# Exchanging the picture axes of q on GpSimd and storing position rows by head, channel and kind

### Which function is being tuned?

```python
x = x + _L0_conv_ref(_ln_c(x), ...)
t = _to_tokens(x)
t = t + _L0_ffn_ref(_ln_t(t), ...)
x = _from_tokens(t, x)
x = x + _L1_conv_ref(_ln_c(x), ...)        # attention, below
...
t = t + _L1_ffn_ref(_ln_t(t), ...)

def _L1_conv_ref(x, qkv_w, qkv_b, proj_w, proj_b, rel_pos_h, rel_pos_w):
    ...
    q, k, v = (qkv[0], qkv[1], qkv[2])
    r_q = q.reshape(b * nH, h, w, hd)
    rel_h = jnp.einsum('bhwc,hkc->bhwk', r_q, Rh)
    rel_w = jnp.einsum('bhwc,wkc->bhwk', r_q, Rw)
    attn_bias = (rel_h[:, :, :, :, None] + rel_w[:, :, :, None, :]).reshape(b * nH, hw, hw)
    attn = jnp.einsum('bqd,bkd->bqk', q, k) * scale + attn_bias
    attn = jax.nn.softmax(attn, axis=-1)
    out = jnp.einsum('bqk,bkd->bqd', attn, v)
    ...
```

### What was edited?

GpSimd copies the two parts (high and low) of q into a new tile `turned` with the picture's axes exchanged, 8 copies of 128x512 f16 a group, and the position units of d = 1 read it with unit stride instead of q with a stride of 16 elements; TensorE waits for the copies before unit 14. Position rows go to DRAM ordered by head, channel and kind, in 4 transfers a group instead of 32, without the 4 unused heads of the second block, and are read in 1 transfer a picture instead of 2. SyncE writes q and k of every group ahead of reading the first pictures' operands, which moves into the last two groups. The additions of proj_b and two norms of GpSimd are spread over the groups, the rounding of wproj moves ahead of the groups, and a few semaphores are merged (left out here).

```diff
@@ -37,7 +37,8 @@
 
 IN_BANK = (0, 1, 2, 3, 0, 1, 2, 0, 1, 3, 0, 1, 2, 3, 0, 1, 2, 3)
 IN_BACK = [next(d for d in range(1, UNITS) if IN_BANK[j - d] == IN_BANK[j]) for j in range(UNITS)]
-QK_OUT, REL_OUT = 16 * QK, 16 * 2 * TH
+QK_OUT, REL_OUT = 16 * QK, 16 * 2
+REL_KINDS = 4
 
 QK_PLACE, REL_PLACE = 2 * QK * QN // (2 * 2 * PX), 2 * 2 * QN // (2 * 2 * PX)
 QROWS = 7 * HD
...
@@ -294,6 +295,7 @@
         rel = over("inputs", "rel", [P, 2, 2, 2, QN], F16)
         prob = late("prob", [P, HEADS, 2 * PX])
         where["late"] = where["inputs"]
+        turned = over("inputs", "turned", [P, 2, 2, QN], F16)
         Zs = late("Zs", [P, 3, PX])
         oinv = late("oinv", [P, 2, HEADS])
         on = late("on", [P, 2, HEADS, HD])
...
@@ -370,6 +372,7 @@
         n_stats, n_mv, n_steps, n_shift = sem("n_stats"), sem("n_mv"), sem("n_norm_steps"), sem("n_shift")
         n_norm, n_pb, n_tp, n_hi, n_lo = sem("n_norm"), sem("n_proj_b_added"), sem("n_transposed"), sem("n_high"), sem("n_low")
         i_filled, i_hi, i_drained = sem("in_filled"), sem("in_high"), sem("in_drained")
+        q_turned = sem("q_turned")
         qk_out, rel_out = sem("qk_written"), [sem(f"rel_written{d}") for d in range(2)]
 
         operands = [sem(f"operands_loaded{i}") for i in range(RING)]
...
@@ -454,70 +457,70 @@
             load(projs[0:REST, 1, :], a["proj_w"][P:C, :], late_in)
             load(projs[REST:P, 1, :], a["proj_w"][P:C, :], late_in)
 
-            load(stage[:, 0, :], a["qkv"][0:P, :], stage_in[0])
-            load(stage[0:REST, 1, :], a["qkv"][P:C, :], stage_in[1])
-            load(stage[REST:P, 1, :], a["qkv"][P:C, :], stage_in[1])
+            load(stage[:, 0, :], a["qkv"][0:P, :], qkv_in)
+            load(stage[0:REST, 1, :], a["qkv"][P:C, :], qkv_in)
+            load(stage[REST:P, 1, :], a["qkv"][P:C, :], qkv_in)
 
             sp.wait_ge(f_res, FFN_DONE)
             for i in range(RING):
-                load(ka[KROWS:SROWS, i, :, :], a["k_rows"], k_const)
-
-            def rel_rows(m):
-
-                return qk_rows[m, 2 * HD:6 * HD, :, :].rearrange("r h x -> (r h) x").rearrange("(h k c) x -> h k c x", h=TH, c=HD)
-
-            def write_inputs(it, last=False):
-
-                def write(m, src, done):
-
-                    dst = qk_rows[m, 0:2 * HD, :, bass.ds(it * QN, QN)]
-                    load(dst.rearrange("(k c) h x -> (c h) k x", k=2), src, done)
+                load(ka[KROWS:QROWS, i, :, :], a["k_rows"][0:REL_KINDS * HD, :, :].rearrange("(k c) h x -> c k (h x)", c=HD), k_const)
+                load(ka[QROWS:SROWS, i, :, :], a["k_rows"][REL_KINDS * HD:, :, :], k_const)
+
+            rows = qk_rows.rearrange("m r h x -> (m r h) x")
+            rel_base = QK * 2 * P
+
+            def head_rows(m):
+
+                return rows[m * 2 * P:(m + 1) * 2 * P, :].rearrange("(r h) x -> r h x", h=TH)
+
+            def write_heads(it):
 
                 sp.wait_ge(i_drained, it * UNITS + QK_UNITS + QK)
                 for m in range(QK):
-                    write(m, qk[:, :, m, :], qk_out)
-                if last:
+                    dst = head_rows(m)[:, :, bass.ds(it * QN, QN)]
+                    load(dst.rearrange("(k c) h x -> (c h) k x", k=2), qk[:, :, m, :], qk_out)
+
+            def write_rel(it, d):
+
+                sp.wait_ge(i_drained, it * UNITS + REL_UNIT + 4 * d + 4)
+                for m in range(2):
+                    count = min(HEADS - m * TH, TH) * HD
+                    first = rel_base + m * P * REL_KINDS
+                    dst = rows[first:first + count * REL_KINDS, :].rearrange("(p k) x -> p k x", k=REL_KINDS)
+                    load(dst[:, 2 * d:2 * d + 2, bass.ds(it * QN, QN)], rel[0:count, d, :, m, :], rel_out[d])
+
+            def load_operands(b, o):
+
+                def heads(buf, row, kinds, first):
+
+                    for m in range(first // TH, (first + HEADS - 1) // TH + 1):
+                        begin, end = max(first, m * TH), min(first + HEADS, (m + 1) * TH)
+                        load(buf[row * HD:(row + kinds) * HD, o, begin - first:end - first, :],
+                             head_rows(m)[0:kinds * HD, begin - m * TH:end - m * TH, bass.ds(b * PX, PX)], operands[o])
+
+                heads(qa, 0, 1, 0)
+                heads(qa, 1, 2, 0)
+                q = REL_KINDS * HD
+                load(qa[KROWS:QROWS, o, :, :],
+                     rows[rel_base:rel_base + HEADS * q, bass.ds(b * PX, PX)].rearrange("(h q) x -> q h x", q=q), operands[o])
+                heads(ka, 0, 2, HEADS)
+                heads(ka, 2, 1, HEADS)
+
+            def load_maxima(b, o):
+
+                load(qa[QROWS:SROWS, o, :, :], negm[:, :].unsqueeze(1).broadcast_to([HEADS, HEADS, PX]), m_row)
+
+            for it in range(B // QB):
+                write_heads(it)
+                if it == B // QB - 2:
+                    load_operands(0, 0)
+                if it == B // QB - 1:
                     sp.wait_ge(z_drained, 1)
                     load_maxima(0, 0)
                 for d in range(2):
-                    sp.wait_ge(i_drained, it * UNITS + REL_UNIT + 4 * d + 4)
-                    for m in range(2):
-                        for h in range(TH):
-                            load(rel_rows(m)[h, 2 * d:2 * d + 2, :, bass.ds(it * QN, QN)].rearrange("k c x -> c k x"),
-                                 rel[h * HD:(h + 1) * HD, d, :, m, :], rel_out[d])
-
-            def load_operands(b, o):
-
-                def heads(buf, row, kinds, first):
-
-                    for m in range(first // TH, (first + HEADS - 1) // TH + 1):
-                        begin, end = max(first, m * TH), min(first + HEADS, (m + 1) * TH)
-                        load(buf[row * HD:(row + kinds) * HD, o, begin - first:end - first, :],
-                             qk_rows[m, 0:kinds * HD, begin - m * TH:end - m * TH, bass.ds(b * PX, PX)], operands[o])
-
-                heads(qa, 0, 1, 0)
-                heads(qa, 1, 2, 0)
-                for m in range((HEADS - 1) // TH + 1):
-                    count = min(HEADS - m * TH, TH)
-                    load(qa[KROWS:QROWS, o, m * TH:m * TH + count, :],
-                         rel_rows(m)[0:count, :, :, bass.ds(b * PX, PX)].rearrange("h k c x -> (k c) h x"), operands[o])
-                heads(ka, 0, 2, HEADS)
-                heads(ka, 2, 1, HEADS)
-
-            def load_maxima(b, o):
-
-                load(qa[QROWS:SROWS, o, :, :], negm[:, :].unsqueeze(1).broadcast_to([HEADS, HEADS, PX]), m_row)
-
-            for it in range(RING - 1):
-                write_inputs(it)
-
-            for b in range(RING - 1):
-                load_operands(b, b)
-
-            for it in range(RING - 1, B // QB):
-                write_inputs(it, it == B // QB - 1)
-                if it == RING - 1:
-                    load_operands(RING - 1, RING - 1)
+                    write_rel(it, d)
+                    if it == B // QB - 2:
+                        load_operands(1 + d, 1 + d)
 
             def step(b, o, ahead):
                 if ahead > 1 and not (isinstance(b, int) and b == 0):
...
@@ -687,8 +690,6 @@
                     next_norm(it * 2 + u, u)
             gp.wait_ge(f_hq, 2 * CHUNKS)
             gp.memset(V[:, :, :, HD:HD + 1], 1.0).then_inc(v_set, 1)
-            for n in range(CHUNKS - 2, CHUNKS):
-                next_norm(n, 0)
             gp.wait_ge(late_in, LATE)
 
             def add_proj_b(n):
...
@@ -698,12 +699,31 @@
                 gp.tensor_tensor(x[:, bass.ds(n * CT, CT), :], x[:, bass.ds(n * CT, CT), :],
                                  proj_b[:, :].unsqueeze(1).broadcast_to([P, CT, C]), ALU.add).then_inc(n_pb, 1)
 
-            add_proj_b(0)
-            with gp.Fori(1, CHUNKS, 1) as n:
-                add_proj_b(n)
+            def turn_queries(it, u):
+
+                if it:
+                    gp.wait_ge(i_filled, it * UNITS)
+                gp.wait_ge(i_drained, it * UNITS + QK_UNITS * u + 2)
+                for m in range(2):
+                    for k in range(2):
+                        images = slice(u * CN, (u + 1) * CN)
+                        last = gp.tensor_copy(turned[:, k, m, images].rearrange("p (b w h) -> p b w h", w=IMG, h=IMG),
+                                              qk[:, k, m, images].rearrange("p (b h w) -> p b w h", w=IMG, h=IMG))
+                last.then_inc(q_turned, 1)
 
             gp.wait_ge(w_hi, 2)
             gp.tensor_tensor(wproj[:, 1:4:2, :], projs[:, :, :], wproj[:, 0:4:2, :], ALU.subtract).then_inc(w_lo, 1)
+            add_proj_b(0)
+            add_proj_b(1)
+            for it in range(B // QB):
+                if 0 < it < B // QB - 1:
+                    next_norm(it + CHUNKS - 3, 0)
+                turn_queries(it, 0)
+                turn_queries(it, 1)
+                if it:
+                    add_proj_b(2 * it)
+                    add_proj_b(2 * it + 1)
+
 
             gp.wait_ge(i_drained, UNITS * (B // QB) - (UNITS - REL_UNIT))
...
```

(59 more changed lines are left out.)

### What did one profiled run look like?

How to read it: one execution, slowest core, us unless ns; L and a number is a source line. 1 busy time by engine, 2 the same in 40 slices (tenths; PEclk the granted TensorE clock), 3 DMA queues, 4 the chain that set the end, 5 groups by cost and what they waited for, 6 DMA issues and landing times.

```text
span 784.5 us, 17532 instructions
## 1 busy us (share of the span) xinstructions
PE 730.7 (93%) x6083; PEld 469.8 (60%) x6083; DVE 513.5 (65%) x1286; ACT 454.6 (58%) x812; POOL 280.2 (36%) x388
## 2 busy tenths in 40 slices
PE   7999676899999979999999999999999999999997
PEld 4787354587796745555555545656565656565664
DVE  6889699866548558888888746454545454546453
ACT  6765799656443457676776664444444444444452
POOL 6437256200171235343241013333434343434332
PEclk9898799988779699999999999999999999999999
DMA  8500000066676644444344000000000000000000
GB/s 237 119 2 1 0 1 0 1 178 164 111 206 168 165 114 131 114 120 112 93 123 103 14 1 1 2 22 1 21 1 20 0 20 0 20 0 20 0 21 21
DMA packets 60995, 48.04 MB, mean 61 GB/s; under 512 B 8135, under 2 KB 51975, under 8 KB 60939
## 3 DMA queue, kind: packets, MB, share of 16 engines
q1 hardware_dynamic: 59124, 43.10, 21.7%
q0 software_dynamic: 1824, 4.33, 2.0%
HBM read 28.40 MB, written 17.83 MB: 59 GB/s over the span
## 4 chain that ended last, share of the span: by engine, by line
PE 62%; DVE 15%; ACT 6%; DMA 6%; issue 6%; SPq 4%; POOL 1%; DVEq 1%; ACTq 0%; POOLq 0%
PE S L1933 12%; PE Z L1965 8%; PE S L1807 7%; PE S L1965 5%; PE S L1726 4%; PE Z L1847 4%; DMA qa<-negm 4%; SPq L411 4%; PE T L1752 3%; PE S L1835 3%; DVE xn L1160 2%; PE Z L1726 2%; PE S L1623 2%; PE S L1858 1%; PE Z L1835 1%
## 5 line engine op out<-in xcount | busy, mean ns | idle before, releaser
L766 POOL TENSOR_TENSOR hl<-hf,hh 128x512 f16<-128x512 f32 x96 | 111.0, 1156 | 208.1 <-ACT hh L1537 208.1
L1049 DVE TENSOR_REDUCE mx<-T 128x2 f32<-128x512 f32 x192 | 128.3, 688 | 34.4 <-PE T L1752 33.1
L1537 ACT ACTIVATE hh<-hf 128x512 f16<-128x512 f32 x96 | 60.5, 630 | 81.5 <-DVE hf L1251 81.5
L1933 PE MATMUL S<-wdown,hh 128*128 128x192 f16 x744 | 86.9, 246 | 0.0
L1500 ACT ACTIVATE prob<-S 128x512 f32<-128x512 f32 x128 | 71.2, 590 | 22.8 <-PE S L1835 19.2
L1965 PE MATMUL S<-T,wgu 128*128 128x512 f16 x336 | 79.4, 379 | 0.2
L1965 PE MATMUL Z<-T,wgu 128*128 128x512 f16 x336 | 79.5, 379 | 0.0
L1752 PE MATMUL T<-ka,qa 112*128 112x256 f16 x384 | 76.1, 280 | 2.9 <-DVE mx L1049 1.5
L1251 DVE TENSOR_TENSOR hf<-Z,sg 128x512 f32<-128x512 f32 x48 | 33.0, 687 | 66.1 <-ACT sg L1533 65.8
L1933 PEld LDWEIGHTS S<-wdown,hh 128*128 128x128 f16 x744 | 63.1, 98 | 10.0 <-issue 5.9
L1251 DVE TENSOR_TENSOR hf<-S,sg 128x512 f32<-128x512 f32 x48 | 33.1, 690 | 50.9 <-ACT sg L1533 50.9
(11 more groups left out here) (284 smaller groups left out, 1420.9 us busy)
## 6 DMA issues: line engine op xcount, KB each, us to landing
qk_rows<-rel SPq DMA_DIRECT2D x128, 64.0 KB, 2.0
qk_rows<-qk SPq DMA_DIRECT2D x12, 512.0 KB, 4.8
qa<-qk_rows SPq DMA_DIRECT2D x32, 128.0 KB, 3.0
qa<-qk_rows SPq DMA_DIRECT2D x16, 256.0 KB, 3.6
x<-in_x SPq DMA_DIRECT2D x8, 384.0 KB, 5.4
out<-x SPq DMA_DIRECT2D x7, 384.0 KB, 2.6
qa<-qk_rows SPq DMA_DIRECT2D x32, 64.0 KB, 2.6
ka<-qk_rows SPq DMA_DIRECT2D x32, 64.0 KB, 2.9
```

Of the source, the lines that this page charges most:

```text
L766: gp.tensor_tensor(hl[:, e % 2, m, :], hf[:, m, :], hh[:, e % 2, m, :], ALU.subtract).then_inc(h_lo, 1)
L1049: dve.tensor_reduce(mx[:, o, :, h], m_ring[h % 2].rearrange("p (t k) -> p t k", t=2), AX.X, ALU.max).then_inc(m_drained, 1)
L1537: act.activation(hh[:, e % 2, m, :], hf[:, m, :], ACT.Copy).then_inc(h_hi, 1)
L1933: last = pe.matmul(d_bank[half][:, t * C:(t + 1) * C], h[:, e % 2, m, tok], wdown[:, w, e, m, :], start=(k == m == 0), stop=(k == 2 and m ...
```

### What were the times without the change?

| what | value |
|---|---|
| time, median of 3 runs | 785.6 us (784.79 to 786.94) |
| profiled execution: its time, its span | 786.3 us, 784.5 us |
| busy share of the span: PE, DVE, ACT, POOL | 93%, 65%, 58%, 36% |
| granted TensorE clock, span / 162 to 171 us / 171 to 180 us | 0.95 / 0.97 / 0.50 |
| DVE busy, 180 to 214 us | 21.17 us of 34 |
| DMA, 162 to 171 us and 171 to 180 us | 262 GB/s and 146 GB/s |
| median landing of a q or k write (512 KB) | 4.8 us |

### Faster or slower?

Run time went down by 3.7%.

The changed kernel takes 756.49 us (median of 4; 756.12 to 761.54) against 786.27 us for the kernel before, run beside it: a ratio of 0.9629 with a 95% interval of 0.9576 to 0.9682, or some 30 us less. The span of the profiled execution fell from 784.5 to 754.4 us.

What follows compares the result with a forecast made beforehand. TensorE's position matmuls were taken to bound the groups, with VectorE the limit once they had unit stride. Savings of 25 us (three cycles), 6 (last group) and 2 (attention's start) sum to 33, giving 753 us, range 745 to 765.

Steps and rivals of the forecast that it cites:

- the strided matmuls cost 8.5 us a group, and the slow clock behind them 1.8: Position matmuls of each group: unit stride takes 96 from 11.3 to 2.8 us; the ten behind them save 1.8 us.
- VectorE limits the cycle to 19.5 us: From group to group: VectorE, busy some 17.3 us a cycle, stops the fall from 27.8 us at 19.5, not 17.5.
- three cycles give 25 us: The three stretches from group to group, each shortened from 27.8 to 19.5 us, together save 25 us.
- 6 us in the last group, with VectorE holding its four units to 5.5 us: Last group: its four strided units, about 12 us with maxima between, fall to 5.5 us, held by VectorE; saves 6 us.
- the fewer position writes (and the clock there) are worth 2 us at the start of the attention: Behind the last group: SyncE's last 16 position writes, 0.42 us each to issue, and the slow clock; 2 us counted.
- TensorE waits at most 1 us a group for GpSimd's copies: Before unit 14: GpSimd's copies, each cheaper than its 1.16 us subtraction, make TensorE wait 1 us a group at worst.

### Why was the prediction right, and where its account was wrong?

**The outcome.** Forecast were 753 us and a range of 745 to 765; the kernel took 756.5 instead of 786.3. The range held, and so did the direction. But the forecast credited nearly all of the gain to the exchanged copy of q, and the gain needs both halves of the change, the copy and the 4 wide position writes a group:

| kernel | time, us | ratio to before |
|---|---|---|
| before: strided q, 32 narrow position writes a group | 786.3 | 1 |
| new stores, q read with the stride (copies made, not read) | 788.1 | 1.0037 (1.0009 to 1.0065) |
| q copied, old layout with 32 writes and two reads | 783.9 | 0.9957 (0.9932 to 0.9981) |
| q copied, new layout but 32 narrow writes | 776.8 | 0.9881 (0.9859 to 0.9903) |
| q copied, 4 wide writes (the change) | 756.5 | 0.9629 (0.9576 to 0.9682) |

**The main cause.** Two resources were nearly full at once while the groups were made: TensorE with its strided matmuls, and SyncE's queue with its position writes. Relieving only one of them leaves the time within half a per cent of 786 us (788.1 and 783.9); relieving both gives 756.5. "A group's cycle" below is the time from its first position unit to that of the next group; groups and pictures are counted from 0. Where the profiled executions spent it (us, read in their timelines):

| stretch | before | new stores, strided | copied, old rows | copied, 32 narrow | changed |
|---|---|---|---|---|---|
| start of the span to group 0's first position unit | 162.1 | 162.0 | 163.0 | 164.0 | 162.1 |
| position units of group 0 to those of group 1 | 27.8 | 27.6 | 26.8 | 21.6 | 19.9 |
| group 1 to group 2 | 27.6 | 29.8 | 18.1 | 19.1 | 19.1 |
| group 2 to group 3 | 30.4 | 31.1 | 29.9 | 29.2 | 26.4 |
| group 3's units, first to last | 17.0 | 17.0 | 8.6 | 8.6 | 8.6 |
| from there to the second picture's first score | 14.8 | 12.4 | 30.5 | 28.0 | 13.5 |
| from there to the end | 504.8 | 504.8 | 505.5 | 505.8 | 504.8 |

With q copied and 32 writes, the cycle of group 1 and the units of group 3 were as fast as in the changed kernel, and the rest paid for it: 29 to 30 us between groups 2 and 3 instead of 26.4, and 28 to 31 us until the second picture's scores instead of 13.5. The scores need row maxima, which SyncE sends in the same queue. With 32 narrow writes in the new layout TensorE stood 11.7 us for picture 0's maxima, sent behind operand reads, and 4.4 us for picture 1's, sent behind the last position write, at 267.5 us of the execution. With the old rows it was 13.1 and 5.2 us, and the second transfer went out at 274.0 us; in the kernel before it went out at 275.3 (TensorE stood 3.9 us for it), and in the changed one at 246.5, where TensorE stood 1.9 and 1.0 us. With 32 writes and the new layout SyncE waited for data in 2.0 of 77 us; in the kernel before it was near that, 10.0 of 80 us.

**Step: the strided matmuls cost 8.5 us a group, and the slow clock behind them 1.8.** Right. The 96 matmuls went from 118 to 31 ns each, and the ten behind them from 3.95 to 2.2 us; the granted clock went from 0.82 to 1.00 over the cycle. The Trainium skill, SBUF — State Buffer, in its section on door 1, the DMA port swizzle, says that accesses within a 16-byte line run at full rate and each one that crosses into a new line pays, so that 2-byte elements can be 8 apart for nothing. The trace agrees for the stride of 16 elements, 32 bytes (118 ns against 31); no run here tried one of 8 or less.

**Step: VectorE limits the cycle to 19.5 us.** Right in size, 19.9 and 19.1 us, but by luck: the limit was not VectorE. Its busy time was put at 17.3 us a cycle, scaled from a stretch of 34 us; over the whole cycle of 27.8 us in the kernel before it was 16.05, and in the changed kernel 15.8 and 15.9. TensorE waited for VectorE 0.2 us in each of the two cycles. It was busy itself for 17.5 and 17.6 us, which is what the forecast gave for TensorE alone, and the rest is a stop of 2.26 us in the first cycle and a wait of 1.4 us for GpSimd's copies in the second. With that wait taken away (a norm of GpSimd moved behind four of the copies) the second cycle was 18.1 us, 17.7 of them TensorE's; the time stayed at 757.0 us, as the first cycle was longer at a lower clock in the execution profiled, and the wait for picture 0's operands grew.

**Step: three cycles give 25 us.** Mis-sized: they gave 20.4 (7.9, 8.5 and 4.0). In the third, TensorE stood 3.55 us before its first product of the maxima, for picture 0's operands. SyncE now reads all of the first three pictures' operands between group 2's q and k writes and group 3's, picture 0's first; it issued the last of the nine at 209.38 us and it landed 4.46 us later. With that read moved a group forward the wait was gone, group 3 came 4.8 us sooner after group 2, and the time was 753.3 us (ratio 0.9574, 0.9532 to 0.9616). This interval overlaps the changed kernel's, so a gain in time is not shown.

**Step: 6 us in the last group, with VectorE holding its four units to 5.5 us.** It gave 8.4 (17.0 to 8.6). VectorE did not hold them: the four units that had a stride went from 12.1 to 3.7 us.

**Step: the fewer position writes (and the clock there) are worth 2 us at the start of the attention.** This is the step that failed. The stretch indeed shortened by 1.3 us between the two kernels, but that is not what the writes are worth: with 32 narrow writes put back the kernel took 776.8 us, 20.3 more, and with the old rows whole 27.4 more. The forecast counted only the last 16 issues. The 32 of a group held SyncE's queue for 16 to 20 us, its q and k writes for 2 more, and the reads of three pictures' operands for 19 to 20 us once, ahead of group 3's writes. In the kernel before all of this just fits beside the groups. With q copied and 32 writes the queue is nearly as late as before: from group 1's q and k writes to the second picture's maxima it took 79 us in the new layout and 84 in the old, against 86 in the kernel before and 65 in the changed one, and TensorE, though done sooner, waits for it. The Trainium skill, DMA: Bandwidth & Descriptors, in Issuing engines are not separate DMA queues, calls the time for starting a transfer usually small relative to the transfer; here one queue started 16 writes of 64 KB in 7.6 us, one every 0.47 us, and that, not the 2.0 us in which one lands, set the time. Its Rules for kernel authors advise to merge many small transfers into large ones, and these runs agree: 776.8 us with 32 writes a group, 756.5 with 4.

**Step: TensorE waits at most 1 us a group for GpSimd's copies.** Near: a copy took 1.14 us, hardly less than the subtraction, and TensorE waited 1.4 us in two groups, because a norm stands ahead of the copies and all eight run in a row, 8.5 us.

**Not foreseen.** TensorE stopped for 2.26 us in the last unit of group 0 while the DMA engines were full. With the loads of constants moved behind group 0's position writes the stop was gone and group 1 came 18.1 us after group 0 instead of 19.9, but the time was not shorter (757.2 us).

**Open.** All kernels timed here other than the one before keep SyncE's new order, with q and k of group 2 written ahead of the first reads, and the other small moves of the change; what they are worth was not tried. Of the 7.1 us between the old rows and 32 narrow writes in the new layout it was not tried which of layout, second read and loading of constants costs what. How much of the narrow writes' cost is issuing and how much a slower rate of the DMA engines was not separated either; their share was 0.80 in the 77 us in which the queue hardly waited, below the 1.0 that they reach elsewhere. Nor was it tried what the 8 of the 32 writes cost that carry unused heads.

### What carries over to other kernels?

When a change takes time from the busiest engine, add up every queue that runs beside it over the same cycle, the issuing of transfers too, and compare it with the new cycle, not the old one. Two halves of a change can each measure as next to nothing (0.4% up and 0.4% down here) and be worth 4% together, so a part that shows no gain is to be tried again once its partner is in. Put a transfer that the next stage waits for ahead of bulk writes in its queue, or make those few (here only the second was tried).

### What did the hardware show?

The strided matmuls ran at one rate at both levels of TensorE's clock, 1.00 (2.4 GHz) and 0.50 (1.2 GHz): the four units of group 0 that have the stride, of 24 matmuls each, began 2.8 us apart all three times, while the clock fell. Two stretches of the kernel before, with the columns of the cycles above (the counts take in matmuls cut by an edge):

```profile
165.90:170.00 4.10, 4.10 (x40) 4.09 (x37) 2.49 (x4) 2.07 (x5) 0.00 (x0) 1.00 0.67 210
...
174.00:177.20 3.20, 3.20 (x30) 3.20 (x28) 0.69 (x1) 0.60 (x1) 0.00 (x0) 0.50 0.68 163
```

So TensorE was busy at its full share in both while it worked at a quarter of the rate that the same matmuls reach with unit stride.

TensorE's stop of 2.26 us came with the DMA engines at a share of 1.04 and went when they had room (0.36). One packet of the instruction queue moved in that stretch (167.6 to 169 us), so it would fit that instructions came late through full engines, but this is argued and not shown. With the stride put back the share was as high, 1.05 from 168 to 170 us, and TensorE, which took four times as long for each matmul, did not stop.
